# Feed-forward with a softmax over experts made from silu, and a norm spread over the chunk before

## The edit

The softmax's exponential is written with silu: with z = logit - peak - 1, silu(z) / (z - silu(z)) = exp(z), and the common factor goes out with the normalisation. This is three more gate steps (22, not 19). Their places move: steps 0 and 1 of a chunk's gates lie at step 6 of the chunk two before, steps 2 to 5 at its step 8, the rest at steps 0 to 3 of the next. The norm of chunk c + 3 is computed in chunk c: stats at steps 5 and 6, moments at step 7, the root on GpSimd after its low part of step 7, the scaling of tiles 0 and 1 at step 8; the scaling of tiles 2 and 3 follows at step 0 of the next chunk. The x turn and the split move from step 4 to 3, the residual from 3 to 4, the gate transpose and the router from 6 to 5.

```diff
@@ -30,10 +30,10 @@
 
 
 
-GATE_STEPS = 19
-GATE_PLACES = (2, 2, 2, 4, 6, 8, 10, 12, 14, 16) + (GATE_STEPS,) * (2 * STEPS - 9)
+GATE_STEPS = 22
+GATE_PLACES = (6, 6, 8, 10, 12, 14, 16, 19) + (GATE_STEPS,) * (2 * STEPS - 7)
 GATE_PLACES_FIRST = (0, 0) + (GATE_STEPS,) * (2 * STEPS - 1)
-GATES_BEGIN = (7, 1)
+GATES_BEGIN = {(6, 1): (0, 2), (8, 0): (2, 4), (8, 1): (4, 6)}
 X_AHEAD = 6
 DMA = 16
 
@@ -68,14 +68,17 @@
     return lambda t: x[:, first + t, :]
 
 
-def norm_stats(dve, nc, c, rows, buf, step, scaled):
-
-    base = c * LN_STEPS
-
-    wait_count(dve, scaled, c)
-    for t in range(TILES):
+def norm_stats(dve, nc, c, rows, buf, step, scaled, tiles=range(TILES)):
+
+    if tiles[0] == 0:
+        wait_count(dve, scaled, c)
+    for t in tiles:
         nc.vector.bn_stats(buf["stats"][:, t, :], rows(t)).then_inc(step, 1)
-    dve.wait_ge(step, base + TILES)
+
+
+def norm_moments(dve, nc, c, buf, step):
+
+    dve.wait_ge(step, c * LN_STEPS + TILES)
 
     nc.vector.memset(buf["spare"][:, :], 0.0)
     for t in range(TILES):
@@ -91,13 +94,14 @@
     nc.gpsimd.tensor_tensor(buf["rstd"][:, :], buf["var_eps"][:, :], buf["power"][:, :], ALU.pow).then_inc(rooted, 1)
 
 
-def norm_scale(dve, nc, c, rows, buf, rooted, scaled):
+def norm_scale(dve, nc, c, rows, buf, rooted, scaled, tiles=range(TILES)):
 
     dve.wait_ge(rooted, 2 * c + 2)
-    for t in range(TILES):
+    for t in tiles:
         last = nc.vector.tensor_scalar(buf["xn"][:, t, :], rows(t), buf["moments"][:, t, 0:1],
                                        buf["rstd"][:, t:t + 1], ALU.subtract, ALU.mult)
-    last.then_inc(scaled, 1)
+    if t == TILES - 1:
+        last.then_inc(scaled, 1)
 
 
 WEIGHTS = ("w1", "w3", "w2", "router", "attn")
@@ -241,7 +245,7 @@
         h_lo = [sb(f"h_lo{s}", [P, CHUNK], F16) for s in range(3)]
         gate_wide = [sb(f"gate_wide{s}", [P, EXPERTS, CHUNK], F32) for s in range(2)]
         gate_rows = sb("gate_rows", [EXPERTS * TILES, P], F32)
-        g = {n: sb(n, [P, TILES, EXPERTS], F32) for n in ("shifted", "first", "chosen")}
+        g = {n: sb(n, [P, TILES, EXPERTS], F32) for n in ("z", "below", "first", "chosen")}
         gate = sb("gate", [P, EXPERTS, TILES], F32)
         top = {n: sb(n, [P, TILES], F32) for n in ("peak", "total", "inverse", "best1", "who1", "best2", "who2")}
 
@@ -250,7 +254,7 @@
         turn_bank, r_bank = bank("turn"), bank("r_b")
         y_bank = [bank(f"y_b{s}") for s in range(2)]
 
-        for i, n in enumerate(("logits", "expd", "score", "biased", "hit", "rank", "rest", "second")):
+        for i, n in enumerate(("logits", "silu_z", "expd", "score", "biased", "hit", "rank", "rest", "second")):
             g[n] = r_bank[:, i * TILES * EXPERTS:(i + 1) * TILES * EXPERTS].rearrange("p (t e) -> p t e", e=EXPERTS)
         logits = g["logits"]
         gate_tp = turn_bank[0:EXPERTS * TILES, 0:P]
@@ -258,8 +262,8 @@
         x_loaded = [sem(f"x_loaded{s}") for s in range(2)]
         gate_loaded = [sem(f"gate_loaded{e}") for e in range(EXPERTS)]
         xt_done, xhi_done, xlo_done = (sem(n) for n in ("xt_done", "xhi_done", "xlo_done"))
-        logits_done, gate_step, expd_done, gate_tp_done, rows_done, rows_stored = (
-            sem(n) for n in ("logits_done", "gate_step", "expd_done", "gate_tp_done", "rows_done", "rows_stored"))
+        logits_done, gate_step, silu_z_done, gate_tp_done, rows_done, rows_stored = (
+            sem(n) for n in ("logits_done", "gate_step", "silu_z_done", "gate_tp_done", "rows_done", "rows_stored"))
         a_done, b_done, silu_done, prod_done, h_done = (
             sem(n) for n in ("a_done", "b_done", "silu_done", "prod_done", "h_done"))
         hhi_done, hlo_done, w2_done, x_added, stored = (
@@ -310,16 +314,23 @@
 
         @block.vector
         def _(dve):
-            def norm(c):
+            def stats(c, tiles=range(TILES)):
                 if c >= CHUNKS:
                     dve.wait_ge(x_added, c - CHUNKS + 1)
                 elif x_dram is not None:
                     dve.wait_ge(x_loaded[c % 2], (c // 2 + 1) * DMA)
-                norm_stats(dve, nc, norm0 + c, chunk_rows(x, c), buf, ln_step, ln_done)
-
-            def scale(c):
+                norm_stats(dve, nc, norm0 + c, chunk_rows(x, c), buf, ln_step, ln_done, tiles)
+
+            def norm(c):
+                stats(c)
+                norm_moments(dve, nc, norm0 + c, buf, ln_step)
+
+            def scale(c, tiles=range(TILES)):
                 wait_count(dve, xt_done, c - made)
-                norm_scale(dve, nc, norm0 + c, chunk_rows(x, c), buf, ln_rooted, ln_done)
+                norm_scale(dve, nc, norm0 + c, chunk_rows(x, c), buf, ln_rooted, ln_done, tiles)
+
+            def has_norm(c):
+                return c < CHUNKS + 2 * more
 
             def split_x(c):
                 dve.wait_ge(xhi_done, c + 1 - made)
@@ -328,55 +339,63 @@
 
             def gates(c, first, last):
 
+
+
                 def wide(v):
                     return v[:, :].unsqueeze(2).to_broadcast([P, TILES, EXPERTS])
 
                 bias = consts["bias"][:, :].unsqueeze(1).to_broadcast([P, TILES, EXPERTS])
                 order = consts["order"][:, :].unsqueeze(1).to_broadcast([P, TILES, EXPERTS])
-                shifted, first_hit, chosen = (g[n][:, :, :] for n in ("shifted", "first", "chosen"))
+                z, below, first_hit, chosen = (g[n][:, :, :] for n in ("z", "below", "first", "chosen"))
                 for step in range(first, last):
                     if step == 0:
                         dve.wait_ge(logits_done, c + 1)
                     elif step == 2:
-                        dve.wait_ge(expd_done, c + 1)
+                        dve.wait_ge(silu_z_done, c + 1)
                     else:
                         dve.wait_ge(gate_step, c * GATE_STEPS + step)
                     if step == 0:
                         done = nc.vector.tensor_reduce(top["peak"][:, :], logits, AX.X, ALU.max)
                     elif step == 1:
-                        done = nc.vector.tensor_tensor(shifted, logits, wide(top["peak"]), ALU.subtract)
+                        done = nc.vector.scalar_tensor_tensor(z, logits, -1.0, wide(top["peak"]), ALU.add, ALU.subtract)
                     elif step == 2:
+                        done = nc.vector.tensor_tensor(below, z, g["silu_z"], ALU.subtract)
+                    elif step == 3:
+                        done = nc.vector.reciprocal(below, below)
+                    elif step == 4:
+                        done = nc.vector.tensor_tensor(g["expd"], g["silu_z"], below, ALU.mult)
+                    elif step == 5:
                         done = nc.vector.tensor_reduce(top["total"][:, :], g["expd"], AX.X, ALU.add)
-                    elif step == 3:
+                    elif step == 6:
                         done = nc.vector.reciprocal(top["inverse"][:, :], top["total"][:, :])
-                    elif step == 4:
+                    elif step == 7:
                         done = nc.vector.tensor_tensor(g["score"], g["expd"], wide(top["inverse"]), ALU.mult)
...
                     else:
                         wait_count(dve, gate_tp_done, c)
@@ -388,8 +407,8 @@
                 at = GATE_PLACES_FIRST if c == 0 else GATE_PLACES
                 if c + 1 < CHUNKS:
                     gates(c + 1, at[2 * e + place], at[2 * e + place + 1])
-                if c + 2 < CHUNKS and (e, place) == GATES_BEGIN:
-                    gates(c + 2, 0, 2)
+                if c + 2 < CHUNKS and (e, place) in GATES_BEGIN:
+                    gates(c + 2, *GATES_BEGIN[e, place])
 
             def swiglu(c, e):
                 n, k = c * STEPS + e, (c + e) % 2
@@ -426,14 +445,22 @@
             def chunk(c):
                 for e in range(STEPS):
                     swiglu(c, e)
-                    if e == 0 and c + 2 < CHUNKS + 2 * more:
-                        norm(c + 2)
-                    if e == 2 and c + 2 < CHUNKS + 2 * more:
-                        scale(c + 2)
-                    if e == 3 and c > 0:
+                    if c == 0 and e == 0:
+                        norm(2)
+                    if c == 0 and e == 1:
+                        scale(2)
+                    if e == 0 and c > 0 and has_norm(c + 2):
+                        scale(c + 2, range(2, TILES))
+                    if e == 3 and c + 2 < CHUNKS + more:
+                        split_x(c + 2)
+                    if e == 4 and c > 0:
                         residual(c - 1)
-                    if e == 4 and c + 2 < CHUNKS + more:
-                        split_x(c + 2)
+                    if e in (5, 6) and has_norm(c + 3):
+                        stats(c + 3, range(2 * e - 10, 2 * e - 8))
+                    if e == 7 and has_norm(c + 3):
+                        norm_moments(dve, nc, norm0 + c + 3, buf, ln_step)
+                    if e == 8 and has_norm(c + 3):
+                        scale(c + 3, range(2))
                     beside(c, e, 1)
 
```

(58 more changed lines are left out.)

## What the kernel has to compute

```python
def ffn(x):                                   # _L0_ffn_ref, 8 experts, top 2
    scores = softmax(x @ router_w)            # float32
    _, sel = top_k(scores + expert_bias, 2)   # chosen with the bias, weighted without
    out = sum over chosen e of scores[e] * (silu(x @ w1[e]) * (x @ w3[e]) @ w2[e])
    return out + silu(x @ sw1) * (x @ sw3) @ sw2

x = L0_attn_x                                 # (32, 256, 128), 8192 rows of 128
x = x + 0.5 * ffn(layernorm(x))
x = x + attention(layernorm(x))               # 16 heads of 8, causal, 256 rows
x = x + 0.5 * ffn(layernorm(x))
```

## Where the time went without the edit

| | us |
|---|---|
| median of three runs | 1307.13 |
| the profiled execution, its own time | 1297.96 |
| its span | 1296.1 |
| TensorE, VectorE, ScalarE, GpSimd busy | 1144.0, 1053.6, 815.9, 548.8 |
| TensorE's wait for the last scaling (xn) before the x turn, a chunk | 1.4 |
| one table load on ScalarE (two a chunk) | 1.28 |
| ScalarE's high part of h, one | 0.626 |
| one product or h on VectorE (128x512) | 0.69 |
| one gate step on VectorE (128x32) | 0.18 to 0.21 |
| four bn_stats of a chunk; four bn_aggr | 0.86; 0.46 |

### One profiled run, no edit

How to read it: one execution, slowest core, us unless ns; L and a number is a source line. 1 busy time by engine, 2 the same in 40 slices (tenths; PEclk the granted TensorE clock), 3 DMA queues, 4 the chain that set the end, 5 groups by cost and what they waited for, 6 DMA issues and landing times. The chain is left out here.

```text
span 1296.1 us, 31853 instructions
## 1 busy us (share of the span) xinstructions
PE 1144.0 (88%) x11588; PEld 671.2 (52%) x11588; DVE 1053.6 (81%) x2621; ACT 815.9 (63%) x1477; POOL 548.8 (42%) x658
## 2 busy tenths in 40 slices
PE   3999989898978999999999999999888989899998
PEld 1555555454543555555555555555545555555555
DVE  6878888878876888888788888888578888888876
ACT  4565656565643666677666676677565666666664
POOL 2455555555531333333233333333335555555545
PEclk9999999999986999999999999999989999999999
DMA  5342424242300000000000000000042423333332
GB/s 167 94 147 76 148 75 147 68 126 73 125 8 1 2 2 2 2 1 2 2 2 2 2 2 2 2 2 2 2 132 75 126 97 114 109 93 131 105 118 91
DMA packets 59864, 80.11 MB, mean 62 GB/s; under 512 B 5568, under 2 KB 26944, under 8 KB 59712
## 3 DMA queue, kind: packets, MB, share of 16 engines
q1 hardware_dynamic: 59712, 78.08, 18.9%
HBM read 73.34 MB, written 4.72 MB: 60 GB/s over the span
## 5 line engine op out<-in xcount | busy, mean ns | idle before, releaser
L648 POOL TENSOR_TENSOR h_lo<-h,h_hi 128x512 f16<-128x512 f32 x288 | 333.7, 1159 | 346.0 <-ACT h_hi L606 346.0
L1086 DVE TENSOR_REDUCE neg_max_at<-score_at 128x2 f16<-128x512 f32 (+1 forms) x384 | 254.0, 690 | 71.6 <-PE score_at L917 66.9
L1206 POOL TENSOR_SCALAR_AFFINE_SELECT probs_at<-probs_at 128x512 f32<-128x512 f32 x256 | 156.3, 634 | 345.7 <-ACT probs_at L1164 345.7
L606 ACT ACTIVATE h_hi<-h 128x512 f16<-128x512 f32 x288 | 180.3, 626 | 130.6 <-DVE h L418 111.1
L1164 ACT ACTIVATE probs_at<-prob_at 128x512 f32<-128x512 f32 x384 | 201.7, 599 | 77.9 <-PE prob_at L949 76.0
L408 DVE TENSOR_TENSOR prod<-a,gate_wide 128x512 f32<-128x512 f32 x256 | 176.5, 690 | 75.2 <-ACT a L598 74.0
L536 PE MATMUL y_b<-w_hi,h_hi 128*128 128x128 f16 x1152 | 208.6, 220 | 2.6 <-POOL h_lo L648 2.6
L536 PE MATMUL y_b<-w_hi,h_lo 128*128 128x128 f16 x1152 | 208.7, 220 | 0.0
L536 PE MATMUL y_b<-w_lo,h_hi 128*128 128x128 f16 x1152 | 208.7, 220 | 0.0
L418 DVE TENSOR_TENSOR h<-prod,b 128x512 f32<-128x512 f32 x256 | 175.9, 687 | 5.3 <-issue 0.3
L598 ACT ACTIVATE a<-a 128x512 f32<-128x512 f32 x256 | 148.9, 582 | 43.0 <-PE a L520 42.1
(11 more groups left out here) (134 smaller groups left out, 2006.9 us busy)
## 6 DMA issues: line engine op xcount, KB each, us to landing
gate_wide<-gate_rows SPq DMA_DIRECT2D x256, 256.0 KB, 5.2
x<-in_L_attn_x_dram SPq DMA_DIRECT2D x16, 256.0 KB, 6.3
out_dram<-x SPq DMA_DIRECT2D x16, 256.0 KB, 7.2
raw_w<-in_L_ffn_w_dram SPq DMA_DIRECT2D x3, 512.0 KB, 6.0
gate_rows<-gate_rows SPq DMA_DIRECT2D x32, 16.0 KB, 1.4
raw_w<-in_L_ffn_sw_dram SPq DMA_DIRECT2D x3, 64.0 KB, 4.1
raw_attn<-in_L_attn_W_Q_dram SPq DMA_DIRECT2D x1, 64.0 KB, 5.0
raw_attn<-in_L_attn_W_K_dram SPq DMA_DIRECT2D x1, 64.0 KB, 2.7
```

Of the source, the lines that this page charges most:

```text
L606: nc.scalar.activation(h_hi[k][:, :], h[k][:, :], ACT.Copy).then_inc(hhi_done, 1)
L648: nc.gpsimd.tensor_tensor(h_lo[k][:, :], h[k][:, :], h_hi[k][:, :], ALU.subtract).then_inc(hlo_done, 1)
L1086: nc.vector.tensor_reduce(dst, src, AX.X, ALU.max, negate=True).then_inc(max_done, 1)
L1206: nc.gpsimd.affine_select(out=p, in_=p, compare_op=ALU.is_ge, fill=0.0, base=0, pattern=[[0, GROUPS], [1, P]], channel_multiplier=-1).then ...
```

## On the chip

New time over old: 0.9679, so faster.

The changed kernel takes 1261.16 us (median of four runs, 1258.71 to 1263.09) against 1302.78 us before: ratio 0.9679, 95% interval 0.9621 to 0.9737, faster by 3.2%. The profiled execution took 1263.09 us.

What follows compares the result with a forecast made beforehand. VectorE was taken to bound the steady feed-forward chunks: 19.8 us of work plus 1.3 us of wait made 21.1 us instead of 22.04, so 27 us over some 30 chunks took 1307 to 1280 us, range 1250 to 1298.

Steps and rivals of the forecast that it cites:

- VectorE's work and waits set the chunk: Steady feed-forward chunks: VectorE runs back to back apart from short waits, 19.2 us of work in a 22.04 us chunk.
- TensorE's 1.4 us wait before the x turn: Ahead of the x turn: moving the four scalings, 2.31 us, away means TensorE no longer waits 1.4 us for them.
- VectorE would stand about 1.3 us at step 8 for the root: Scalings of tiles 0 and 1: root ready 3.3 us after h of step 7, VectorE there after 2.0 us.
- The chain: After h of step 7: ScalarE copy 0.63, low part 1.16, root 0.20 and 1.01, hand-overs some 0.3, in all 3.3 us.
- The sum: Steady chunk: about 19.8 us of VectorE work plus 1.3 us of wait gives 21.1 us, a gain of 0.9 us.
- the 0.65 and 0.23 us: VectorE's waits in the kernel before: 0.65 us ahead of the shared product, 0.23 us before the last product.
- VectorE's other work would grow from 19.2 to 19.8 us: Steady chunk: three added small gate operations of about 0.2 us bring VectorE's work from 19.2 to 19.8 us.
- the some 30 chunks of the sum: Both feed-forward phases: 0.9 us gained in each of some 30 steady chunks, 27 us in all.

Runs made afterwards that it cites:

- all at step 0: The changed kernel with all four scalings at step 0 of the next chunk, none at step 8: 1258.87 us.
- with its gates in time: The changed kernel with Exp and 19 gate steps put back, placed one to two places earlier than in a first try: 1254.44 us.
- no table loads: The kernel before with Copy in place of Exp, its 19 gate steps at their old places: 1254.12 us.

## Afterwards

### Why the direction held and the gain was larger than forecast

**The main cause.** The kernel became faster because VectorE no longer stands 1.99 us a chunk for a silu that ScalarE was late with, and ScalarE was late because it loaded its tables for Exp and back, 1.28 us each, in front of that silu. The kernel before with nothing changed but a Copy in place of that Exp (which leaves the exponential out, and with it the loads) went from 22.03 to 19.96 us a chunk (1254.1 us). The other half of the change, the spread norm, takes back part of it: the silu form alone ran at 19.44 us a chunk and 1237.2 us, the two together at 20.34 us and 1261.2 us. In all VectorE's waits fell from 2.87 to 1.35 us a chunk and its work from 19.16 to 18.99 us.

**That VectorE's work and waits set the chunk: right.** TensorE's 1.4 us wait before the x turn, which the forecast expected to end by moving the scalings, was a result of the same table loads: it went when they went, with the norm where it had been. That VectorE still leads once the loads are gone is read from the traces: with the silu form alone and with Copy for Exp it waits the same 0.87 us a chunk, and the 0.52 us between the two chunks (19.44 and 19.96) is the difference of its work (18.57 and 19.09). TensorE alone doesn't hold them there: two chunks of the kernel with Copy, in which the scalings were short, took 19.17 us.

**That VectorE would stand about 1.3 us at step 8 for the root: right.** It stood 1.35 us in the chunk read (1.4 on average, 19.5 us in 14 times). The chain is as forecast: high part, low part 1.16, root 0.20 and 1.01. The sum also left out, without a reason, the 0.65 and 0.23 us that VectorE had waited ahead of the shared and the last product. No such wait is left in the steady chunks of the changed kernel, so this came out, but it was not argued: with the silu form alone they stayed (0.64 and 0.22 us). With moments and root one step earlier the wait for the root went and the kernel took 1240.3 us, 19.62 us a chunk. That is 0.72 us less for a wait of 1.35 us, as the two scalings at step 8 then took 2.06 us and not 1.36.

**That VectorE's other work would grow from 19.2 to 19.8 us: wrong, it fell to 19.0 us.** This term of the sum was mis-sized by 0.8 us, half of what the chunk gained. The forecast took the other durations of the kernel before as fixed. Measured from the start of each operation to the start of the next, the three more gate steps cost 0.62 us as forecast (3.53 to 4.15), but the four scalings went from 2.24 to 1.79 us, stats and moments with their memset from 1.29 to 1.08, products and h from 10.90 to 10.77. The scalings are the large item, and their time depends on what GpSimd does beside them. Four took 2.31 us beside low parts (before), 1.11 us clear of them (the silu form alone), 2.73 us beside two (all at step 0); a pair took 1.36 us beside one, 2.06 us beside two (root one step earlier) and 0.60 us clear (the change).

The kernel before shows it by itself. In most chunks GpSimd's low parts lie like this, and the four scalings take 2.31 us:

```profile
206.91 1.16 POOL L648 TENSOR_TENSOR h_lo<-h,h_hi 128x512 f16<-128x512 f32 x1
208.34 1.15 POOL L648 TENSOR_TENSOR h_lo<-h,h_hi 128x512 f16<-128x512 f32 x1 [0.27 <-ACT h_hi L606]
```

In two of the steady chunks of the first phase they fell between two low parts and took 1.11 us, and these two chunks took 21.17 us instead of 22.03 (VectorE, then GpSimd):

```profile
98.58 1.11 DVE L98 TENSOR_SCALAR xn<-x,moments,rstd 128x128 f32<-128x128 f32 x4
```

```profile
97.63 1.16 POOL L648 TENSOR_TENSOR h_lo<-h,h_hi 128x512 f16<-128x512 f32 x1
99.41 1.31 POOL L648 TENSOR_TENSOR h_lo<-h,h_hi 128x512 f16<-128x512 f32 x1 [0.62 <-ACT h_hi L606]
```

No kernel took the low part away alone, but the single scalings leave little room for another cause. Of the 1536 in the eight profiles, the 878 that touch no operation of GpSimd took 0.33 to 0.35 us; the 340 that took over 0.40 us all ended 0.08 to 0.09 us after an operation of GpSimd had ended. The Trainium skill, page "SBUF — State Buffer", section "Who interferes with whom", says that VectorE and GpSimd share a pair of ports under an exclusive lock, that `tensor_scalar` can take it when its operands allow a 2-port mode, and that the engine that comes second then blocks until the first one's instruction is over. The traces fit: one scaling has a median of 0.34 us and a longest of 1.10 us in the changed kernel, nearly the length of a low part.

**The size.** The forecast was 21.1 us a chunk and, from 1307.1 us, 1280 us. The chunk took 20.34 us and the kernel 1261.2 us, from 1302.8 us. The chunk's 1.69 us over the some 30 chunks of the sum would be 51 us; the two phases gave 41.7 us. Chunk 0 of each phase, which has two norms to do now, took 2.7 and 2.5 us more (23.3 to 26.0 and 24.0 to 26.5). The attention between gave back 5.3 us more, which leaves 36 us of span.

**Why the parts don't add.** Alone, the silu form took 2.6 us off a chunk and the spread norm, with its gates in time, 1.9 us. Together they took 1.7 us. Either one ends the same delay: without the loads nothing is late, and with the spread norm the loads run while VectorE stands for the root, which leaves 0.29 us of wait for the silu. What is left of the second, once the first is there, is its own wait and longer scalings: from the silu form alone to the whole change VectorE's waits grew from 0.87 to 1.35 us a chunk and its work from 18.57 to 18.99 us. With the norm spread, putting Exp back with its 19 gate steps cost nothing: 20.13 us against 20.34.

**The attention's 5.3 us** goes with the granted clock. The clock changes there between full (in the changed kernel 1.00 from 394 to 467 us, 2.4 GHz) and half (0.50 from 360 to 392 us, 1.2 GHz), and the figures below are means over both. 540 us of the stretch, the same code in both, before and after (busy us of TensorE, its weight load, VectorE, ScalarE, GpSimd, then the granted clock as a share of full speed, DMA share, GB/s):

```profile
375.00:915.00 540.00, 485.69 (x5634) 278.22 (x5632) 438.52 (x931) 359.15 (x709) 166.54 (x274) 0.97 0.01 2
```

```profile
355.00:895.00 540.00, 486.70 (x5587) 278.17 (x5588) 435.20 (x925) 356.99 (x705) 164.45 (x271) 0.95 0.01 2
```

Over all profiles the distance between the two phases' shared products went with the run's clock: 590.3 and 590.9 us at 0.977, 593.6 at 0.974, 595.1 at 0.972, 595.7 at 0.971, 596.2 at 0.969, 603.9 at 0.961, 605.2 at 0.957. Whether the denser feed-forward lowers the clock is open: the kernel before also had runs at 0.971, the changed one at 0.976.

### What to carry to other kernels

Cost a change in two parts by each part alone and by what is left for it once the other is there: two waits in a row on different engines may be one delay seen twice. Moving work earlier pays only if its whole chain moves; here a root of 1.2 us on GpSimd, put behind a 1.16 us operation one step ahead of its reader, made a wait of 1.35 us. One step more hid it, but only 0.72 us of that reached the chunk, as the scalings then ran beside GpSimd's low parts. Read the duration of a VectorE operation together with what GpSimd does at the same time, and don't carry it over to a place where that differs.

### What the runs showed of the hardware

- A 128x128 f32 `tensor_scalar` of VectorE from SBUF to SBUF took 0.33 to 0.35 us wherever GpSimd stood idle (878 cases; in a row the next one starts after 0.26 us, so four take 1.11 us). Begun beside a 128x512 `tensor_tensor` of GpSimd it ended 0.08 us after that one did, and the profile shows this as a longer duration (up to 1.27 us) and not as idle time before it. GpSimd's own operation, 1.16 us as a rule, took 1.30 us (the silu form alone) and 1.21 us (no table loads) where a scaling had begun ahead of it.
- In the kernel with the spread norm and the Exp a table load is 1.28 us and the next activation starts 0.01 us after it; the load begins 0.02 us after the activation ahead ends (206.03 after a silu of 205.41 + 0.60; 208.09 after a copy of 207.46 + 0.61). The Trainium skill, page "ScalarE: Activation LUTs", section "What ACT_TABLE_LOAD costs", has about 1283 ns for the load, which agrees with the mean of 1283 ns here. It adds a drain of about 1380 ns to each switch; no such time lies around the loads in this trace.
- A reciprocal of 128x32 took 0.35 us in the changed kernel, where the other small steps of that shape took 0.18 to 0.22.
